# Graph attention and a normalised adjacency product: first weights issued by ScalarE's queue, first x group in pieces of one, one and two tiles

## The edit

The first half of the weights (512 KB) is no longer loaded by four transfers of SyncE's queue but by two, each of two chunks, that ScalarE issues as its first instructions. SyncE's queue loads the first x tile, then the second, then the third and fourth, each with a semaphore of its own, instead of the first and then the other three. PE waits for the weights before the first and the third chunk of product 0, for the second x tile at product 1 and for the last piece at product 2.

```diff
-        wseq_in = [sem(f"wseq_in{k}") for k in range(KC)]
+        wseq_in = [sem(f"wseq_in{k}") for k in range(KC // 2)]
+        x1_in = sem("x1_in")
...
-            sp.dma_start(XT[0][:, :, 0:P], x_t[:, 0:P].rearrange("(k p) i -> p k i", p=P)).then_inc(x0_in, 16)
-            for k in range(KC):
-                sp.dma_start(WS[:, k, 0:DD], w_seq[k * P:(k + 1) * P, 0:DD]).then_inc(wseq_in[k], 16)
-            sp.dma_start(XT[0][:, :, P:GT * P], x_t[:, P:GT * P].rearrange("(k p) i -> p k i", p=P)).then_inc(x_in[0], 16)
+            for lo, hi, landed in ((0, 1, x0_in), (1, 2, x1_in), (2, GT, x_in[0])):
+                sp.dma_start(XT[0][:, :, lo * P:hi * P], x_t[:, lo * P:hi * P].rearrange("(k p) i -> p k i", p=P)).then_inc(landed, 16)
...
                 if n == 1:
+                    pe.wait_ge(x1_in, 16)
+                if n == 2:
                     pe.wait_ge(x_in[0], 16)
...
-                    if n == 0:
-                        pe.wait_ge(wseq_in[k], 16)
+                    if n == 0 and k % 2 == 0:
+                        pe.wait_ge(wseq_in[k // 2], 16)
...
         def _(sc):
             A = nc.scalar.activation
+
+            for k in range(0, KC, 2):
+                sc.dma_start(WS[:, k:k + 2, 0:DD], w_seq[k * P:(k + 2) * P, 0:DD].rearrange("(k p) d -> p k d", p=P)).then_inc(wseq_in[k // 2], 16)
```

## The computation

```python
seq    = (x @ W_seq).reshape(N, H, DH)                       # the stage that the change touches
score1 = einsum('nhd,d->hn', seq, a1); score2 = einsum('nhd,d->hn', seq, a2)
scores = leaky_relu(score1[:, :, None] + score2[:, None, :], 0.2) + (1 - adj) * MASK_VAL
attn   = softmax(scores, axis=-1)
hidden = einsum('hij,jhd->ihd', attn, seq).reshape(N, D) @ W_out + b_out
x      = layernorm(x + elu(hidden))
# then: y = (1e-8 * ones) @ normalised(adj + adj.T) @ x, and layernorm(x + y)
```

## Baseline

| what | value |
|---|---|
| median of the runs | 755.12 us |
| profiled execution: time, span | 754.55 us, 752.7 us |
| PE busy | 733.6 us (97%) |
| VectorE, ScalarE busy | 529.9 us, 424.2 us |
| granted TensorE clock, mean | 0.989 |
| chain that ended last: PE, VectorE, DMA, issue, SyncE's queue | 84%, 6%, 3%, 3%, 2% |
| first product moved out by ScalarE | at 8.49 us |
| first matmul of the attention heads | at 79.49 us |

### One profiled run, no edit

The page is one execution under the profiler, slowest core; times in us unless marked ns, Lnnn a source line. Parts: engine busy times, 40 slices in busy tenths (PEclk is TensorE's granted clock), DMA queues, the critical chain, the costliest instruction groups (busy, mean ns, idle before and its releaser), DMA issues.

```text
span 752.7 us, 24055 instructions
## 1 busy us (share of the span) xinstructions
PE 733.6 (97%) x10983; PEld 566.4 (75%) x10983; DVE 529.9 (70%) x866; ACT 424.2 (56%) x353; POOL 145.6 (19%) x166
## 2 busy tenths in 40 slices
PE   7998999999999999999999999999999999999996
PEld 5877999999999999999999996444344444444442
DVE  2578799999999999999999993788731101333332
ACT  2689879898898988989888962323221101000000
POOL 3556000001121312114000001575322100000000
PEclk9998799999999999999999999999999999999999
DMA  7995412413332443324211123895069500011001
GB/s 283 410 366 216 137 31 75 130 59 78 57 71 59 87 79 63 70 57 81 59 45 45 45 59 71 162 188 112 28 92 170 74 1 1 28 43 43 35 36 42
DMA packets 33302, 71.32 MB, mean 95 GB/s; under 512 B 3360, under 2 KB 13600, under 8 KB 31136
## 3 DMA queue, kind: packets, MB, share of 16 engines
q1 hardware_dynamic: 25136, 52.99, 20.2%
q0 software_dynamic: 8064, 16.78, 16.4%
HBM read 77.89 MB, written 8.65 MB: 115 GB/s over the span
## 4 chain that ended last, share of the span: by engine, by line
PE 84%; DVE 6%; DMA 3%; issue 3%; SPq 2%; ACT 1%; POOL 1%; POOLq 0%; DVEq 0%; ACTq 0%
PE bank L598 21%; PE bank L703 14%; PE bank L599 12%; PE bank L690 11%; PE bank L651 7%; PE bank L604 4%; PE bank L603 4%; PE bank L602 4%; DMA RG<-in_adj_t_dram 3%; PE bank L659 3%; DVE RZ L961 1%; PE bank L525 1%; ACT MT L726 1%; SPq L322 1%; PE bank L561 1%
## 5 line engine op out<-in xcount | busy, mean ns | idle before, releaser
L598 PE MATMUL bank<-RP,RG 128*128 128x132 f16 x3072 | 377.0, 221 | 0.2 <-DVE RG L974 0.2
L599 PE MATMUL bank<-RP,MT 128*128 128x66 f16 x3072 | 376.5, 197 | 0.0
L784 ACT ACTIVATE RZ<-RZ,TAB 128x2048 int8<-128x2048 f32 x160 | 306.5, 1993 | 18.4 <-DVE RG L974 17.6
L598 PEld LDWEIGHTS bank<-RP,RG 128*128 128x128 fp8e4 x3072 | 285.9, 98 | 0.6 <-DVE RG L974 0.3
L599 PEld LDWEIGHTS bank<-RP,MT 128*128 128x128 fp8e4 x3072 | 285.5, 98 | 0.0
L603 PE MATMUL bank<-RP,RG 128*128 128x66 f16 x1024 | 199.4, 195 | 0.0
L604 PE MATMUL bank<-RP,MT 128*128 128x66 f16 x1024 | 199.2, 195 | 0.0
L602 PE MATMUL bank<-RP,RG 128*128 128x66 f16 x1024 | 198.4, 194 | 0.0
L961 DVE TENSOR_SCALAR RZ<-RZ,TAB 128x2048 int8<-128x2048 f32 x96 | 121.5, 1266 | 0.0
L974 DVE TENSOR_TENSOR RG<-RZ,MT 128x512 int32<-128x512 int32 x160 | 108.2, 676 | 3.9 <-ACT RZ L784 3.9
L703 PE MATMUL bank<-RZ,MT 128*128 128x512 f16 x512 | 110.7, 379 | 0.0
(11 more groups left out here) (115 smaller groups left out, 793.8 us busy)
## 6 DMA issues: line engine op xcount, KB each, us to landing
RG<-in_adj_t_dram SPq DMA_DIRECT2D x16, 1024.0 KB, 8.5
RZ<-s_rows_dram SPq DMA_DIRECT2D x64, 256.0 KB, 3.3
seq_copy_dram<-SEQ SPq DMA_DIRECT2D x8, 528.0 KB, 4.6
RZ<-in_x_dram SPq DMA_DIRECT2D x16, 256.0 KB, 3.3
RP<-in_adj_p_dram POOLq DMA_DIRECT2D x8, 512.0 KB, 8.2
RP<-in_adj_tp_dram POOLq DMA_DIRECT2D x8, 512.0 KB, 12.3
out_dram<-W SPq DMA_DIRECT2D x16, 256.0 KB, 2.0
RQ<-in_x_t_dram SPq DMA_DIRECT2D x2, 1024.0 KB, 15.0
```

The costliest lines, as they stand in the source:

```text
L598: mm(bank[:, c:c + WW], step, both, start=(j == 0 and i % IB == 0), **ends)
L599: last = mm(bank[:, c:c + WW].rearrange("p (e c d) -> p e c d", e=2, c=2)[:, :, 1, :], mask, PN[:, u, j, 4:6, :], start=False, **ends)
L784: A(Z[:, m % NZ, :], S1B[u], ACT.Sign, bias=S2[:, h, j:j + 1], scale=-1.0).then_inc(z_ready, 1)
```

## Timing with the edit

About level: a run takes 0.2% less time than it did.

The changed kernel took 753.74 us (median of 17 runs, 751.11 to 756.26) against 755.19 us of the kernel before (17 runs, 753.57 to 756.76): ratio 0.998, 95% interval 0.9971 to 0.9989, that is 1.45 us less.

A forecast was written before the change was run, and what follows sets the result against it. The prediction took the chain through landings of adjacency tiles, then ScalarE's casts, to bound the kernel, so only a sooner stream of loads counts: 755.1 - 0.5 = 754.6 us, range 752.8 to 756.6 us.

The forecast's parts named there:

- PE gains 1.0 to 2.4 us at 8.5 us: In the first 9 us: the first product runs nearly unbroken, the second follows at once, gaining PE 1.0 to 2.4 us.
- That gain isn't on the path: From 14.61 to 42.03 us the chain runs almost wholly through adjacency-tile landings, then ScalarE's casts, so PE's gain doesn't set the end.
- only the stream of loads counts: SyncE issues three transfers ahead of a1 and a2 instead of six, so everything later is asked for 1.4 us sooner.
- The stream comes 0 to 1.4 us sooner, most likely 0.5 us: Loads behind the first ones: the stream comes 0 to 1.4 us sooner, most likely 0.5 us.
- the hole stays: Between 5 and 10 us the DMA engines' hole (share 0.59, 194 GB/s) behind the first loads was expected to stay.
- PE waits about 3 us for the tops: At 48.59 us, where PE already waits 0.88 us, a PE 2 us ahead waits about 3 us.
- The way to slower: Second x tile's short packets delay the stream 0.6 us; PE's longer waits lower its clock; row sums 1.5 us late; 757.2 us.
- The total, 754.6 us: Whole kernel: 755.1 - 0.5 = 754.6 us; chance of over 0.2% faster 0.29, within 0.2% 0.52, slower 0.19.

## Looking back

### Why the prediction was right in sign and range, and wrong in its path

The main cause: in the changed kernel PE's own row of products from 5 us on sets when the kernel ends, and the change makes that row's start steady and unbroken. The first half of this is shown, the second is read from few profiles, and the size of the gain, 1.45 us, isn't wholly accounted for. Delaying the fifth product by added matmuls, with all loads as changed, raised the time from 753.66 to 755.54 us, the level of the kernel before (755.42 us); the small step for the tops of the heads followed the fifth product by 33.9 us with the delay and without. At equal granted clock (0.993) the delay cost 2.2 us.

- *PE gains 1.0 to 2.4 us at 8.5 us, since its first product takes 4.3 us where 1.9 us would do.* Wrong in its size. The first products did become an unbroken row, but the fifth product started at 14.21 us against 14.24 us. They ran at half speed, 634 ns a matmul where later ones take 379 ns, until 9.0 us before and 9.2 us after. Unbroken, the first product took 3.5 us at that speed (5.06 to 8.60 us in the changed kernel), so only about 0.8 of the 4.3 us were waiting. I took the 1.9 us from the next three products, nearly all of them at full clock. And product 0 started 0.85 us later, since the first x tile took 4.2 us to land beside the weights instead of 3.0 us.
- *That gain isn't on the path; only the stream of loads counts.* This step failed. The chain of waits of before did run through adjacency tiles up to 42.01 us, but PE's row of products lay only 0.44 us under it: before, the tops came 34.35 us behind the fifth product, in the changed kernel 33.91 us. I read the chain as if its runner-up were far. With the stream put back by 0.9 us (three small transfers ahead of a1 and a2) the kernel took 753.77 us, ratio 0.9979 to before. With the weights on ScalarE's queue but x in one and three tiles, the stream came 1.7 us sooner than before and the time was that of before (ratio 1.0003). So the sooner stream doesn't give the gain by itself, and putting back two thirds of it takes nothing away.
- *The stream comes 0 to 1.4 us sooner, most likely 0.5 us; the hole stays.* The second x group landed 1.4 us sooner (12.8 against 14.2 us), the upper bound, and the hole between 5 and 10 us stayed (DMA share 0.66 against 0.59). The move was worth little: it took away 1.6 us of ScalarE's waits, while PE's row lay only 0.44 us beneath.
- *PE waits about 3 us for the tops.* It waited 0.55 us: there was no lead to wait off.
- *The way to slower: the second x tile delays the stream, and longer waits of PE lower its clock.* Neither came: the stream was 1.4 us sooner, and the mean granted clock of the two profiles went from 0.989 to 0.993.
- *The total, 754.6 us.* Measured 753.74 us: the forecast gain was 0.5 us, the measured one 1.45 us, from another cause. That the time lies in the range is luck as far as the path goes: the range was wide enough to hold it (752.8 to 756.6 us).

What makes up the 1.45 us, as far as the profiles show. In two profiles with the first loads and products of before the tops came at 48.59 and 48.81 us, in four with the changed ones at 48.12, 48.63, 47.78 and 47.76 us: 48.70 against 48.07 us on average, 0.63 us. That is a weak figure: the one at 48.63 us, of the kernel with the three small transfers, is no sooner than before, and its runs had the whole gain. In three profiles with the loads of before, PE's second product waited for the x tiles until 8.51, 9.36 and 9.91 us; with the whole change product 0 started at 4.98 to 5.06 us in all five profiles and nothing stopped PE in the next four products. The timed runs fit that: of 87 runs of the kernel before, beside these experiments, 26 took 756.5 us or more, of 36 runs of three kernels with the whole change (the changed one again, with the three small transfers, with PE's gap filled) none did, while the shortest of either lie together (752.02 and 751.74 us). Both edits are needed: the weights' queue alone gave ratio 1.0003, the pieces alone 1.0012 (with a1, a2 and the stream later than before).

The other part, about 0.8 us, goes with the clock further on. In the comparison with the delayed products the mean granted clock was 0.9907 for the kernel before and 0.9924 for the changed one, 0.0017 x 750 = 1.3 us of full clock. In the two profiles first compared, before had some three microseconds at clock 0.50 behind the gap at 62 us, and after had none. Filling that gap with matmuls kept the clock there at 1.00 and gained nothing (ratio 0.9997 to before).

The larger place is around the row sums and the first matmuls of the heads. In all four profiles of kernels with the gain, the trace's record of the clock stood at 0.50 there for 6.8 us; in all seven of kernels without it, the one with delayed products among them, for 10.2 us, and the last part of that falls on the heads. The timed runs say the same: the granted clock read 0.993 in 11 of 87 runs of the kernel before and in 24 of 53 with the whole change, and 0.990 or less in 22 and in 3. Chance doesn't readily give that. Where both read 0.993 the two kernels take the same (753.1 and 753.0 us); where both read 0.991 they are still 1.2 us apart (755.1 and 753.9 us).

How the start of PE's row brings the better clock at 74 us stays open, and so does what the long runs of before looked like: the profiles of before were of 754.55 and (with the gap filled) 753.69 us. One profile doesn't stand for a median here: with the weights in two transfers of SyncE's queue the tops came 1.9 us later than in the profile of before, and the runs took as long as before (755.81 against 755.94 us).

### What to carry to other kernels

A chain of waits names the longest path, not the distance of the next one: here an engine 0.44 us beneath it took over as soon as the loads moved, so look for the waits that are short (0.2 to 0.9 us here) on both sides before calling either free. A duration for the first products of a kernel has to be taken from the first rows, since they ran at half speed. Where loads of several pieces feed the first products, test the edits together too: each alone left PE a stop, and none of the gain.

### What the runs showed of the hardware that I had not expected

- The profile's clock column showed 1.00 over the first 10 us while the matmuls took 634 ns, the same as at 64 us under a shown clock of 0.50. The trace holds no record of the granted clock ahead of 9.0 us (before) and 9.2 us (after), which is when the durations change. There the durations tell the clock, not the column.
- Half speed at the start ended at 7.5 to 10.3 us in nine profiles and at about 11.0 and 13.1 us in two; these two, weights' queue alone and weights in two transfers of SyncE, had a stop of 0.5 us at about 6.9 us. Two are too few to call the stop the cause.
- The same transfers landed up to 1.4 us apart in different profiles (x tiles 2 to 4: PE started on them at 8.51, 9.36 and 9.91 us).
- A transfer issued 0.87 us sooner landed only 0.3 us sooner in one kernel, while in the changed one 1.2 us gave 1.4 us.
